# Adjacency load cut to part of its columns, the rest turned by TensorE (graph layers, one core)

## The chip, the cores and the metric

The kernel runs on one core of one Trainium2 chip. The metric is the device time of one execution in microseconds (us).

## The reference

The kernel computes four graph layers over 4096 nodes with 64 features. `adj` is a symmetric 4096x4096 matrix of zeros and ones in float32. Only layer 0 matters here:

```python
a = bernoulli(...); adj = logical_or(a, a.T) or eye      # symmetric, 0 or 1
deg  = adj.sum(axis=0) + 1.0
dinv = rsqrt(deg)
z    = dinv[:, None] * (x @ W)
out  = relu(dinv[:, None] * (adj.T @ z + z) + b)
x    = layernorm(x + out)                                # then layers 1 to 3
```

Layer 1 is an attention of 8 heads with `adj` as its mask, layer 2 a Chebyshev polynomial (three products with `adj`), layer 3 one more product with `adj` and a last norm.

## The kernel before

The 4096 rows of `adj` are 32 row tiles of 128 (T = 32). All of `adj` is kept in SBUF as one byte an element (`adj8`, 128 x 32 x 4096, the float8 code of one is the byte 56) and serves all four layers. It is loaded once, in layer 0, from HBM in float32.

The load: SyncE issues 64 transfers (L383 to L387), two halves of 2048 columns to a row tile, 1 MB each, into six staging buffers (`stage`, three row tiles deep). A buffer is loaded again when it has been cast.

The casts: ACT casts the first half of row tile j (`cast_half`, L502), DVE the second (L933). Each cast also sums its half along the row into `deg2`. DVE adds both sums (`degree`, L939), ACT takes the root (L508), DVE the reciprocal (L944), `dinv`. All this is in the order j = 0 to 31 on both engines. Among it DVE copies the four groups of x @ W out of PSUM (L968, in rows 0 to 3) and, behind row 8, builds the attention weights (`score_weights`, L948).

POOL (L446 to L462) scales one row tile of x @ W by `dinv`, splits it into three bfloat16 parts (`z_part`, two buffers), signals `z_ready`, and in two more operations prepares what L738 adds for the node itself.

TensorE (L741 to L754) takes the row tiles in the same order. For row tile j it adds the loop term of row tile j - 1 (L738, two matmuls), then for each of the 32 column tiles it uses the 128x128 block `adj8[:, j, it]` as weights and the three parts of z, 64 columns each, as moving data: 96 matmuls (L747). The sums stand in banks 0 to 3 for the whole layer; banks 4 to 7 serve the transposes and products at the start and are not used from then to the end of the layer. All row steps are unrolled. Behind row 31 comes `keep_busy` (L766), which marks the end of this stage in the trace, and then the norm, the features and the attention.

The order of work on each engine is written out by hand; semaphores tie the engines together.

## Time and profile before

| | |
|---|---|
| time, median of 3 runs | 1120.23 us (1119.61 to 1123.01) |
| the profiled execution, its own time | 1119.85 us |
| its span, first to last instruction | 1118.1 us |
| mean granted TensorE clock | 0.88 |
| TensorE matmuls, busy | 838.7 us |
| DVE, busy | 943.4 us |
| ACT, busy | 906.5 us |
| POOL, busy | 88.2 us |
| read from HBM | 85.79 MB |

The profile is one execution. Its page gives the busy time of each engine, 40 slices of the span with the busy share in tenths, the DMA queues and the chain of work that ended last. PE is TensorE's matmuls, PEld its weight loads. In the views by instruction a line of the kernel (L747) names a group, "out<-in" its tiles, and the brackets behind a time tell how long the engine had been idle and what ended that. "issue" there is idle time for which the profile shows no one to wait for. The granted clock is 1.00 at 2.4 GHz and 0.50 at 1.2 GHz.

### The profile page before, as it was taken

To read this page: it belongs to the slowest core of one execution; us is meant where nothing else is said; L and a number is where in the kernel's file an instruction comes from. 1 tells how busy PE (TensorE), PEld (TensorE's weight loads), DVE (VectorE), ACT (ScalarE), POOL (GpSimd) and SP (SyncE) were. 2 spreads that over 40 slices of the span, in tenths; PEclk is the share of its full clock that TensorE was granted. 3 is DMA by queue.
4 is the path that set the end of the run, shared out by engine and by line. 5 is a ranking of instruction groups with operands and counts; after the bars stand their busy time and mean duration, and the time that the engine had idled before them with its cause. 6 is when DMAs were issued, how large, how long until landed. Compare 5 with 4: busy or idle time off the path is not lost.

```text
span 1118.1 us, 37721 instructions
## 1 busy us (share of the span) xinstructions
PE 838.7 (75%) x16966; PEld 763.0 (68%) x16966; DVE 943.4 (84%) x1050; ACT 906.5 (81%) x514; POOL 88.2 (8%) x270
## 2 busy tenths in 40 slices
PE   4877776566766666775767755767569999999996
PEld 4777775466766666775767755667558888887885
DVE  3564556799999999999999999999977776779898
ACT  3444434799999999999999998999958787887885
POOL 1443432000000000000000004010000000000000
PEclk7988988789798797888888877988879999999999
DMA  9999991400202002001010020010000000000001
GB/s 329 416 415 417 416 417 52 174 3 3 77 3 78 4 4 77 3 3 79 3 77 3 4 79 3 3 45 3 2 1 1 1 1 1 1 1 1 1 6 33
DMA packets 21745, 90.50 MB, mean 81 GB/s; under 512 B 11217, under 2 KB 11473, under 8 KB 12369
## 3 DMA queue, kind: packets, MB, share of 16 engines
q1 hardware_dynamic: 20688, 87.82, 19.8%
q8 instruction: 142, 2.33, 0.9%
q10 hardware_dynamic: 896, 0.20, 0.1%
q14 instruction: 19, 0.15, 0.0%
HBM read 85.79 MB, written 2.23 MB: 79 GB/s over the span
## 4 chain that ended last, share of the span: by engine, by line
DVE 30%; PE 25%; ACT 16%; issue 14%; DMA 13%; SPq 1%; DVEq 0%; ACTq 0%; POOL 0%; POOLq 0%
PE bank L863 17%; DMA big<-in_adj_dram 13%; ACT big L614 10%; DVE big L1086 9%; DVE big L1095 7%; ACT low L614 5%; PE bank L826 3%; DVE ring L1190 2%; DVE adj L936 2%; PE bank L877 2%; DVE low L1065 1%; DVE low L1086 1%; PE bank L874 1%; PE bank L834 1%; DVE low L1074 1%
## 5 line engine op out<-in xcount | busy, mean ns | idle before, releaser
L614 ACT ACTIVATE big<-big,low 128x4096 fp8e4<-128x4096 f32 x108 | 394.6, 3696 | 13.8 <-PE bank L826 11.6
L826 PE MATMUL bank<-low,big 128*128 128x54 bf16 x6656 | 243.7, 197 | 143.7 <-DVE big L1086 133.7
L826 PEld LDWEIGHTS bank<-low,big 128*128 128x128 fp8e4 x6656 | 222.7, 103 | 154.2 <-issue 153.2
L1086 DVE TENSOR_TENSOR big<-big,adj 128x1024 int32<-128x1024 int32 x208 | 254.1, 1245 | 6.7 <-ACT big L614 4.0
L863 PE MATMUL bank<-ring,rhs 128*128 128x512 f32 x1024 | 247.2, 396 | 4.9 <-DVE ring L1190 2.4
L637 ACT ACTIVATE ring<-adj 128x2048 fp32r<-128x2048 fp8e4 x114 | 212.9, 1910 | 34.1 <-PE bank L863 33.9
L1095 DVE TENSOR_SCALAR big<-big,low 128x4096 uint8<-128x4096 f32 x100 | 234.5, 2345 | 1.3 <-DVE low L1112 0.7
L863 PEld LDWEIGHTS bank<-ring,rhs 128*128 128x128 f32 x1024 | 189.3, 189 | 48.3 <-DVE ring L1190 6.5
L1190 DVE CAST ring<-adj 128x2048 fp32r<-128x2048 fp8e4 x142 | 171.2, 1223 | 37.5 <-PE bank L863 36.9
L614 ACT ACTIVATE low<-big,low 128x4096 fp8e4<-128x4096 f32 x48 | 177.3, 3693 | 0.0
L834 PE MATMUL bank<-low,adj 128*128 128x54 bf16 x4096 | 173.7, 198 | 2.8 <-issue 2.3
L834 PEld LDWEIGHTS bank<-low,adj 128*128 128x128 fp8e4 x4096 | 147.6, 103 | 4.1 <-issue 4.0
L936 DVE TENSOR_SCALAR_CACHE_REDUCE adj<-big 128x2048 uint8<-128x2048 f32 x32 | 73.1, 2286 | 76.9 <-DMA big<-in_adj_dram 76.7
L747 PE MATMUL bank<-low,adj 128*128 128x64 bf16 x3072 | 111.3, 203 | 5.5 <-issue 5.3
L747 PEld LDWEIGHTS bank<-low,adj 128*128 128x128 fp8e4 x3072 | 110.5, 106 | 6.2 <-issue 6.1
L826 PE MATMUL bank<-low 128*128 128x54 bf16 x1536 | 53.4, 193 | 45.9 <-DVE low L1086 44.8
L510 ACT ACTIVATE root<-deg 128x1 f32<-128x1 f32 x32 | 6.5, 203 | 94.1 <-DVE deg L942 94.1
L826 PEld LDWEIGHTS bank<-low 128*128 128x128 fp8e4 x1536 | 48.6, 101 | 49.3 <-issue 48.8
L505 ACT ACTIVATE adj<-big 128x2048 uint8<-128x2048 f32 x32 | 60.6, 1895 | 6.6 <-DMA big<-in_adj_dram 6.6
L1086 DVE TENSOR_TENSOR low<-low,adj 128x1024 int32<-128x1024 int32 x48 | 58.7, 1223 | 1.6
L738 PE MATMUL bank<-low,ident 128*128 128x64 f32 x64 | 14.4, 307 | 35.1 <-POOL low L458 35.1
L468 POOL MEMSET low<- 128x512 f32 x1 | 0.5, 524 | 452.7 <-DVE low L1118 452.7
(140 smaller groups left out, 547.2 us busy)
## 6 DMA issues: line engine op xcount, KB each, us to landing
big<-in_adj_dram SPq DMA_DIRECT2D x64, 1024.0 KB, 12.7
big<-scratch_rows SPq DMA_DIRECT2D x7, 2048.0 KB, 8.3
big<-scratch_rows SPq DMA_DIRECT2D x3, 512.0 KB, 3.9
feat<-in_x_dram SPq DMA_DIRECT2D x2, 512.0 KB, 5.7
scratch_x<-big SPq DMA_DIRECT2D x4, 256.0 KB, 2.8
big<-scratch_x SPq DMA_DIRECT2D x1, 1024.0 KB, 5.8
out_dram<-feat SPq DMA_DIRECT2D x8, 128.0 KB, 2.0
low<-in_L_gnn_weight_dram SPq DMA_DIRECT2D x8, 16.0 KB, 2.5
```

The lines of the kernel that those rows point to most:

```text
L505: nc.scalar.activation(adj8[:, j, 0:NH], stage[2 * j % STAGES], ACT.Copy, scale=ONE_FP8, accum_out=deg2[:, 0, j:j + 1])\
L614: nc.scalar.activation(mask[k % RING].bitcast(FP8), s_row[e], ACT.Sigmoid, bias=k_cur[:, k:k + 1], scale=STEP, saturate=False).then_inc(cm ...
L637: nc.scalar.activation(slot(n), slot_source(n), ACT.Copy).then_inc(conv_act, 1)
L747: last = nc.tensor.matmul(bank[it // 8][:, (it % 8) * F:(it % 8 + 1) * F], adj8[:, j, it * P:(it + 1) * P].bitcast(FP8), z_part[:, j % 2, ...
L826: last = nc.tensor.matmul(bank[SUM_BANKS[e][it // PER_BANK]][:, c0:c0 + C3], m8[:, it * P:(it + 1) * P], g[:, jt, e, :, :].rearrange("p q ...
L834: last = nc.tensor.matmul(bank[4 + t // 2 % 2][:, t % 2 * C3:(t % 2 + 1) * C3].rearrange("p (m c) -> p m c", c=D + 1), adj8[:, j, t * P:(t ...
L863: last = nc.tensor.matmul(bank[c][:, :], rhs[:, j, :, :].rearrange("p e f -> p (e f)"), slot(n)[:, a, 512 * b:512 * (b + 1)], start=(j == ...
L877: last = nc.tensor.matmul(bank[c][:, k * P + a * F:k * P + (a + 1) * F], moved[:, m % 2, (2 * k + a) * P:(2 * k + a + 1) * P], fold[:, 0 i ...
L936: v.tensor_scalar(adj8[:, j, NH:2 * NH], stage[h % STAGES], ONE_FP8, 0.0, ALU.mult, ALU.add, accum_out=deg2[:, 1, j:j + 1]).then_inc(stage ...
L1086: v.tensor_tensor(m32, m32, a32, ALU.bitwise_and).then_inc(mask_ready, 1)
L1095: v.tensor_scalar(mask[k % RING].bitcast(U8), s_row[e], n_cur[:, k:k + 1], ONE_FP8, ALU.is_gt, ALU.mult)\
L1190: v.tensor_copy(slot(n), slot_source(n)).then_inc(conv_dve, 1)
```

## The change

The matrix is symmetric, so a block below the diagonal is the transpose of one above it. Row tiles 0 to 3 are loaded whole, 4 to 11 from column 512 on, 12 to 31 from column 1536 on; ACT and DVE still take one half each of what is loaded. The blocks left out, 8 x 4 + 20 x 12 = 272, come from row tiles that are already in SBUF: four blocks make a "turn" (i, q), where TensorE multiplies `adj8[:, 4q + r, i]` for r = 0 to 3 with an identity in bfloat16 into one PSUM bank (4 to 7 in turn) and ACT (even turns) or DVE (odd ones) casts the bank into `adj8[:, i, 512q : 512q + 512]` and sums it along the row. The degree of a row tile is the sum of two to five such parts, so it waits for its turns.

`plan_turns` spreads the 68 turns over the row steps. With the numbers given it puts four into each of the steps 2 to 18 and none elsewhere: step 2 has (4,0) to (7,0), step 10 (12,2) to (15,2), step 18 (30,2) and (31,0) to (31,2). They are issued behind the column tiles 3, 7, 11 and 15 of the step. In step s ACT and DVE first cast the row tile that becomes known there, s + 1 for s up to 10 and s + 2 from 11 on, and then leave the turns of step s.

Besides: POOL has four buffers of z and from row tile 22 on works on two row tiles at once; `score_weights` and two of the product copies stand ahead of DVE's first cast; ACT copies all transposes ahead of its own.

```diff
+LEAD = [1] * 11 + [2] * 21
+TURNS_OF_STEP = 4
+WIDTHS = (0, 4), (4, 8), (12, 20)
+
+def first_block(j):
+    return max(first for first, rows in WIDTHS if j >= first)
+
+def plan_turns(t, quad):
+    known_at = [next(s for s in range(t) if s + LEAD[s] >= i) for i in range(t)]
+    pending, plan = [], []
+    for s in range(t):
+        loaded = s + LEAD[s]
+        before = s - 1 + LEAD[s - 1] if s else -1
+        for q in range(t // quad - 1):
+            if before < quad * q + quad - 1 <= loaded:
+                pending += [(i, q) for i in range(quad * q + quad, t) if first_block(i) > quad * q]
+        pending.sort()
+        due = sum(known_at[i] <= s + 1 for i, q in pending)
+        n = max(due, TURNS_OF_STEP)
+        plan.append(pending[:n])
+        pending = pending[n:]
+    return plan
...
+        def half_of_row(j, c):
+            w = (N - first_block(j) * P) // 2
+            return slice(N - (2 - c) * w, N - (1 - c) * w)
...
-                sp.dma_start(stage[h % STAGES], adj_t[j][:, c * NH:(c + 1) * NH]).then_inc(stage_loaded[h % STAGES], 16)
+                cols_of = half_of_row(j, c)
+                sp.dma_start(stage[h % STAGES][:, 0:cols_of.stop - cols_of.start], adj_t[j][:, cols_of]).then_inc(stage_loaded[h % STAGES], 16)
...
-            for j in range(T):
-                u, t = j % 2, slice(j, j + 1)
+            for j, n in [(j, 1) for j in range(SINGLE)] + [(j, 2) for j in range(SINGLE, T, 2)]:
...
-                pool.wait_ge(rows_free, j + 3)
-                pool.wait_ge(dinv_ready, j + 1)
+                pool.wait_ge(rows_free, j + n)
+                pool.wait_ge(dinv_ready, j + n)
...
+            def leave_turned(n):
+                i, q = TURNS[n]
+                act.wait_ge(turned, n + 1)
+                nc.scalar.activation(adj8[:, i, QW * q:QW * (q + 1)], bank[4 + n % 4][:, :], ACT.Copy,
+                                     scale=ONE_FP8, accum_out=deg_part[:, i, 2 + q:3 + q]).then_inc(turn_left_act, 1)
...
+            for s in range(T):
+                for j in rows_known(s):
+                    if j == 0:
+                        continue
+                    if j == T - 4:
+                        act.wait_ge(prod_done, GROUPS)
+                    cast_half(j)
+                    root_of_degree(j)
+                for n in range(TURNS_BY_STEP[s], TURNS_BY_STEP[s + 1]):
+                    if n % 2 == 0:
+                        leave_turned(n)
...
+            def turn(n):
+                i, q = TURNS[n]
+                if n == 0:
+                    pe.wait_ge(turner_ready, 1)
+                    pe.wait_ge(tr_copied, GROUPS)
+                    pe.wait_ge(prod_copied, GROUPS)
+                pe.wait_ge(stage_read_act, QUAD * (q + 1))
+                pe.wait_ge(stage_read_dve, QUAD * (q + 1))
+                if n >= 4:
+                    pe.wait_ge(turn_left_dve if n % 2 else turn_left_act, (n - 4) // 2 + 1)
+                for r in range(QUAD):
+                    last = nc.tensor.matmul(bank[4 + n % 4][:, r * P:(r + 1) * P], adj8[:, QUAD * q + r, i * P:(i + 1) * P].bitcast(FP8), turner,
+                                            start=True, stop=True)
+                last.then_inc(turned, 1)
...
+                    here = len(TURN_PLAN[j])
+                    for n in range(min(here, it * here // HALF), min(here, (it + 1) * here // HALF)):
+                        turn(TURNS_BY_STEP[j] + n)
...
+                turns = turns_of_row(j)
+                if turns >= 1:
+                    dve.wait_ge(turn_left_act, (turns + 1) // 2)
+                if turns >= 2:
+                    dve.wait_ge(turn_left_dve, turns // 2)
+                v.tensor_reduce(deg[:, j:j + 1], deg_part[:, j, 0:2 + first_block(j) // QUAD], AX_X, ALU.add).then_inc(deg_ready, 1)
...
+            score_weights()
+            copy_product(0)
+            copy_product(1)
+            for s in range(T):
+                for j in rows_known(s):
+                    if j == T - 4:
+                        dve.wait_ge(prod_done, GROUPS)
+                    cast_half(j)
+                    if j == 0:
+                        copy_product(2)
+                    degree(j)
+                    inverse_root(j)
+                    if j == 0:
+                        copy_product(3)
+                for n in range(TURNS_BY_STEP[s], TURNS_BY_STEP[s + 1]):
+                    if n % 2 == 1:
+                        leave_turned(n)
```

## Rows read from the trace of the kernel before

**Rows 1.** The page: DMA's busy tenths and GB/s in 40 slices; a queue.

```profile
DMA  9999991400202002001010020010000000000001
GB/s 329 416 415 417 416 417 52 174 3 3 77 3 78 4 4 77 3 3 79 3 77 3 4 79 3 3 45 3 2 1 1 1 1 1 1 1 1 1 6 33
...
q8 instruction: 142, 2.33, 0.9%
```

**Rows 2.** Order of time, end of the stage: start us, us, engine, line.

```profile
174.83 2.29 DVE L936 TENSOR_SCALAR_CACHE_REDUCE adj<-big 128x2048 uint8<-128x2048 f32 x1 [1.99 <-DMA big<-in_adj_dram]
...
185.37 2.32 PE L766 MATMUL bank<-adj 128*128 128x512 fp8e4 x10
```

**Rows 3.** Waits, 20 to 186 us: us in total, times, longest.

```profile
ACT root L510 <- DVE deg L942: 91.4, 31, 4.5
DVE adj L936 <- DMA big<-in_adj_dram: 62.3, 30, 3.6
```

**Rows 4.** Order of time, a middle row (tile 16), all engines.

```profile
98.47 2.29 DVE L936 TENSOR_SCALAR_CACHE_REDUCE adj<-big 128x2048 uint8<-128x2048 f32 x1 [1.98 <-DMA big<-in_adj_dram]
...
101.29 0.16 DVE L946 RECIPROCAL dinv<-root 128x1 f32<-128x1 f32 x1 [0.27 <-ACT root L510]
...
103.46 2.29 DVE L936 TENSOR_SCALAR_CACHE_REDUCE adj<-big 128x2048 uint8<-128x2048 f32 x1 [2.00 <-DMA big<-in_adj_dram]
...
104.43 2.96 PE L747 MATMUL bank<-low,adj 128*128 128x64 bf16 x96
104.53 0.32 POOL L462 TENSOR_TENSOR low<-low 128x64 f32<-128x64 f32 x1 [0.18 <-POOL low L461]
```

**Rows 5.** Order of time, TensorE's matmuls in rows 0 to 7.

```profile
25.38 4.24 PE L747 MATMUL bank<-low,adj 128*128 128x64 bf16 x96
...
32.39 0.86 PE L747 MATMUL bank<-low,adj 128*128 128x64 bf16 x24 [0.42 <-issue]
...
38.78 4.24 PE L747 MATMUL bank<-low,adj 128*128 128x64 bf16 x93 [1.56 <-issue]
...
43.11 1.13 PE L747 MATMUL bank<-low,adj 128*128 128x64 bf16 x33
44.98 2.01 PE L747 MATMUL bank<-low,adj 128*128 128x64 bf16 x63 [0.74 <-issue]
...
47.99 1.97 PE L747 MATMUL bank<-low,adj 128*128 128x64 bf16 x62
51.13 1.15 PE L747 MATMUL bank<-low,adj 128*128 128x64 bf16 x34 [1.16 <-issue]
...
52.98 2.85 PE L747 MATMUL bank<-low,adj 128*128 128x64 bf16 x92
57.27 0.29 PE L747 MATMUL bank<-low,adj 128*128 128x64 bf16 x4 [1.44 <-issue]
```

**Rows 6.** DMA queues, 32.4 to 36.2 us, then 36.2 to 37.4.

```profile
q1 hardware_dynamic: 221, 1.61, 102.3%
...
q8 instruction: 1, 0.02, 5.6%
```

**Rows 7.** Order of time, DVE: product copy; first and last of `score_weights`.

```profile
17.77 0.69 DVE L968 COPY low<-bank 128x512 f32<-128x512 f32 x1
...
59.93 0.20 DVE L955 TENSOR_TENSOR low<-low 64x64 f32<-64x64 f32 x1
...
62.13 0.29 DVE L959 COPY low<-low 128x256 f32<-128x256 f32 x1
```

**Rows 8.** The last attention weight: its issue, and us to landing.

```profile
5.41 0.45 ACTq L493 DMA_DIRECT2D low<-in_L_gnn_att_neigh_dram  x1
...
low<-in_L_gnn_att_neigh_dram ACTq DMA_DIRECT2D x1, 32.0 KB, 9.4
```

**Rows 9.** Busy time and granted clock, 93 to 99 us; TensorE's row.

```profile
93.00:99.00 6.00, 4.67 (x81) 4.67 (x82) 3.15 (x5) 2.44 (x5) 2.85 (x11) 0.50 1.01 418
...
94.81 5.26 PE L747 MATMUL bank<-low,adj 128*128 128x64 bf16 x96
```

More of the change, by code:

```diff
@@ L43, in on_dve @@
     return (k + 1) * part // whole > k * part // whole
+LEAD = [1] * 11 + [2] * 21
[17 more added lines that the diff above has]
+        pending = pending[n:]
+    assert not pending
+    return plan
 class Chain:
@@ L252, in graph_layers, with turns_of_row, rows_known @@
         block = ctx.enter_context(nc.Block())
+        QUAD, SINGLE = 4, 22
+        QW = QUAD * P
+        TURN_PLAN = plan_turns(T, QUAD)
+        TURNS = [turn for turns in TURN_PLAN for turn in turns]
+        TURNS_BY_STEP = [sum(len(turns) for turns in TURN_PLAN[:s]) for s in range(T + 1)]
+        def half_of_row(j, c):
+            w = (N - first_block(j) * P) // 2
+            return slice(N - (2 - c) * w, N - (1 - c) * w)
+        def turns_of_row(j):
+            return max((n + 1 for n, (i, q) in enumerate(TURNS) if i == j), default=0)
+        def rows_known(s):
+            return range(0 if s == 0 else s + LEAD[s - 1], min(T, s + LEAD[s] + 1))
         SUM_BANKS = (2, 3, 0, 1), (6, 7, 0, 1)
@@ L456, in _ @@
[L456 to L462 removed]
+                chain.do(nc.gpsimd.tensor_copy(part[:, :, 0, :], xw[:, t, :]))
```

74 lines of the change are left out of this document (36 added, 38 removed).

## Prediction, made before the changed kernel was run

> **What bounds the kernel now.** I read the page first. Its 40 slices show the adjacency load: for the first sixth of the span the DMA engines are full at 415 to 417 GB/s, and afterwards they are idle [rows 1]. The change touches only this stage, from the start to the last row step of layer 0, which ends where `keep_busy` begins, at 185.4 us [rows 2]. What follows is the same code and is shifted as a whole, so only the end of this stage is worked out.
>
> Next, the list of waits between 20 and 186 us. DVE waits 62.3 us for adjacency data, and ACT waits 91.4 us for DVE's degrees [rows 3]. The data is late and the engines are not. The time-ordered view of one middle row shows the order inside a row [rows 4]: DVE casts the second half at 98.47 as soon as it has landed, the degree, root and reciprocal end at 101.45, POOL splits z, and the adjacency matmuls of row 16 start at 104.43, 6.0 us after the landing. The next landing comes 4.99 us after the one before. The last row lands at 174.83 and TensorE finishes it at 185.4, 10.6 us on [rows 2]. So the load is the bound now.
>
> The last view is TensorE alone, rows 1 to 7 [rows 5], where its idle time is not all waiting for z. There are four stops "issue" in the middle of a row, ended at 38.78, 44.98, 51.13 and 57.27. Between one and the next lie 93+2+33 = 128, 63+2+62 = 127 and 34+2+92 = 128 matmuls, each with its weight load: 256 instructions each time, every 6.2 us. The instruction queue carried 2.33 MB in 142 packets, 16.4 KB each [rows 1]. Nothing of it moved between 32.4 and 36.2 us, and one packet did between 36.2 and 37.4 [rows 6]. TensorE had begun the block at 32.39 [rows 5], so the code for the next one waited about 3.9 us behind adjacency packets, moved, and was used at 38.78. I conclude that TensorE's code comes in blocks of 256 instructions, one fetched while the one before runs, and that under a full load a block takes 6.2 us. A row of the old kernel is 98 matmuls with their weight loads and a wait, 197 instructions, 4.8 us at that rate, just under the 4.99 us of a landing. It is hidden today; any code that is added to a row is not.
>
> **What goes.** 272 blocks of 128x128 f32 are 17.8 MB. At 417 GB/s that is 42.7 us of load. Rows 0 to 3 still take 5.0 us each, rows 4 to 11 take 7/8 of it, 4.4 us, and rows 12 to 31 take 5/8, 3.1 us.
>
> **What is added on each engine**, in each of the row steps 2 to 18 (68 turns, four a step):
> - TensorE: 16 matmuls of 128 columns. At full clock 96 matmuls of 64 columns take 2.96 us, 31 ns each [rows 4], and ten of 512 columns take 2.32 us, the last 0.38 us being the latency of one, so 216 ns each [rows 2]. Between them 128 columns cost 57 ns; the outer bounds are 31 ns and 2 x 31. A step gains 0.9 us (0.5 to 1.0) and goes from 3.3 to 4.2 us of work. Its code grows by 32 instructions and about one separate wait a turn, to 233.
> - DVE: the cast of 1280 in place of 2048 elements falls from 2.29 to about 1.5 us, and two leaves of 512 elements come in at the 0.69 us of the copy from a bank [rows 7]. From cast to reciprocal 98.47 to 101.45 is 3.0 us [rows 4]; the new sum is 3.0 - 0.8 + 1.4 = 3.6 us a step (4.2 for rows 4 to 11, under their 4.4).
> - ACT: cast about 1.3, two leaves at 0.6 plus a read of the accumulator, root 0.2: about 3.0 us. POOL: from the reciprocal's end at 101.45 to the end of its last operation (104.53 + 0.32) 3.4 us for a single row [rows 4]; a pair is at worst two. Neither is above TensorE's 4.2 us.
> - The start: `score_weights` (2.5 us, [rows 7]) now stands first on DVE and waits for the last attention weight, which lands 9.4 us after its issue at 5.41, so at 14.8 [rows 8]. The first cast is behind it and two copies of 0.69: it starts at 18.7 and not at 15.56, and the first reciprocal ends at about 22.3, z at 25.0. TensorE was in row 0 only from 25.4 on [rows 5], since it had to make the last products first, so this costs nothing. Row 1 ended with the stop that its code set, at 32.39, and 24 matmuls; the code up to there is the same, so row 2 keeps its start of 33.1 [rows 5]. The added GpSimd copy of the identity lies before its first wait that matters.
> - A new loop. Turns of step s must be left by ACT and DVE before row s+2's degree (s+3's from step 11 on). It is 2.7 us to the last turn, 0.9 for its leave, 2.1 cast, 0.9 to the reciprocal, 2.6 on POOL: 9.2 us over two steps, 4.6 each, in steps 2 to 10; over three steps 3.0, which decides nothing.
>
> **Where the bound goes.** With the load at 3.1 to 4.4 us a row, the slowest per row becomes TensorE: its own work at 4.2 us, or its code. At 6.2 us a block, 233 instructions take 5.6 us. I expect the block's time to fall as the load eases: its part that is waiting, 3.7 us, is spent behind adjacency packets, which shrink from 8 KB to 7 and 5 KB, and from step 4 on the load itself is no longer full because the casts are tied to the turns. My estimate is 2.3 us of waiting behind 5 KB packets and the 2.5 us of the rest, 4.8 us a block at full load. The number that no row shows is this fall; its ends are 6.2 (no fall) and no limit at all (the code always in time, 3.3 or 4.2 us a row).
>
> The Trainium skill says in "Runtime: NRT & Kernel Launch", section "Instruction fetch mechanics", that code is refilled in blocks of 256 instructions while the block before runs, and that this cost is mostly hidden. The trace agrees with the block size and not with "hidden": four stops of 0.7 to 1.6 us. By that rule alone rival B below would be the forecast.
> "DMA: Bandwidth & Descriptors", section "Queues, rings and completion order", has each engine of the DMA switch between queues after a whole packet; that would make the wait go with the bytes of what is ahead, the shape I assume. No row here shows smaller packets.
>
> **The sum.**
> - Row 2 starts: 33.1.
> - Rows 2 and 3, load full, 5.6 each: 44.3.
> - Rows 4 to 10, 7 KB packets, a block at 5.4 to 5.7 and the loop of 4.6 with a stop in it, 5.2 each: 80.7.
> - Rows 11 to 18: work 4.2, code 233/256 x 4.8 = 4.4; 4.4 each: 115.9.
> - Rows 19 to 31, no turns. Row 20 is the last one tied to a turn; the buffers hold three rows more, so rows 24 to 31 are still to load, 25 us, until 141. While this lasts a row takes 197/256 x 4.8 = 3.7 us, seven rows: 141.8. The other six at 3.3: 161.6.
> - TensorE's clock: it fell to half (1.2 of 2.4 GHz) after idle stretches, as between 93 and 99 us, where the granted clock was 0.50 and a row took 5.26 us [rows 9]. With fewer waits I take one or two such falls, 1.6 us in all: 163.2.
>
> The stage ends at 163.2 for 185.4: 22.2 us less. The profiled execution took 1119.85 us around its span of 1118.1, 0.4 us under the median 1120.23. Forecast: 1119.85 - 22.2 = 1097.6 us. Its own range is 1091 to 1104, from 5.0 to 5.6 in rows 4 to 10, 4.2 to 4.7 in rows 11 to 18, and zero to three falls of the clock.
>
> **The rivals.**
> - B: the code is always in time. For: there is no such stop after 57.27, and the load is lighter. Against: after 57.27 a row needs only 197 instructions in 5 us, which stays under the limit. Rows 2 to 10 at the loop's 4.6, rows 11 to 18 at 4.2, rows 19 to 31 at 3.3: 33.1 + 41.4 + 33.6 + 42.9 = 151.0. Time 1085.5.
> - C: a block takes 6.2 us whenever the load runs, whatever the packets' size, because it waits for a number of packets and not for bytes. Rows 4 to 10 at 5.5, rows 11 to 18 (load three quarters full) at 5.1, rows 19 to 31 five and a half at 4.8 and the rest at 3.3: 44.3 + 38.5 + 40.8 + 26.4 + 24.8 = 174.8. Time 1109.
> - D, the slow one: 6.2 us a block up to the end, so that the added code costs more than the saved load gives. 17 steps of 233 and 13 of 197 instructions are 25.5 blocks, 158 us, and the stage ends at 191.2: time 1125.7. It decides from (185.4 - 33.1)/25.5 = 5.97 us a block on. Against: at the end the DMA is idle.
> - E: the whole 42.7 us is saved, 1077. TensorE's 17 x 0.9 us would have to be hidden, and before rows 12 on there is no room: its floor is B.
> - That the turns don't replace the load can be left out: the slices of the DMA would stay as they are.
>
> **Chances.** Forecast 0.50; B 0.20; C 0.17; D 0.05; E 0.03; something unforeseen in the new waits 0.05. The range reaches from B to C: 1084 to 1112, which leaves out D, E and the unforeseen. This kernel's measurement can't tell less than 0.3%, 3.4 us, from no change. Faster by more than that: 0.92. Within it 0.04, slower 0.04.
>
> **What would show it.** The DMA's full slices end near 141 us. TensorE's stops "issue" lie 256 instructions apart in steps 2 to 18 and their distance falls from 6.2 to under 5 us (B: no stops; C: 6.2 throughout while the load runs). DVE waits little for adjacency data in steps 4 to 18 and much for TensorE's turns. Steps 11 to 18 take 4.2 to 4.7 us, steps 19 to 25 3.7. `keep_busy` starts near 163. The prediction is wrong if a step of the middle takes DVE or ACT longer than TensorE, or if the granted clock stays at half through several rows.

## The result: 1110.2 us, less than half of the forecast gain

The changed kernel takes 1110.19 us in the median (five executions, 1109.41 to 1114.1), against 1120.23 before: a ratio of 0.9915, interval 0.9894 to 0.9937. It is faster by 10.0 us, where 22.2 were forecast (1097.6). The profiled execution took 1111.98 us around a span of 1110.2, with a mean granted clock of 0.897.

The page of the changed kernel (the DMA engines' busy tenths and GB/s in 40 slices, and one of the costliest groups, the casts that empty a turned bank):

```profile
DMA  9988850400202002001010020010000000000001
GB/s 334 391 298 292 290 232 4 174 3 2 79 3 79 3 3 79 3 20 61 3 78 4 3 79 2 3 45 3 2 1 1 1 1 1 1 1 1 1 5 34
...
L1032 DVE TENSOR_SCALAR_CACHE_REDUCE adj<-bank 128x512 uint8<-128x512 f32 x34 | 23.3, 688 | 28.3 <-PE bank L822 28.3
```

Against [rows 1], the adjacency load no longer runs at 415 to 417 GB/s but at 290 to 300 in the slices after the second. There are fewer bytes, and they don't finish early in proportion: the last ones land at 156.15 us, where the prediction had 141, because something else now sets the pace.

The list of waits between 20 and 186 us of the changed kernel (us in total, times, longest):

```profile
ACT root L575 <- DVE deg L1043: 45.9, 32, 5.4
DVE adj L1032 <- PE bank L822: 28.3, 27, 3.7
...
ACT adj L570 <- PE bank L822: 22.8, 19, 3.1
PE bank L832 <- issue: 22.7, 17, 3.1
...
DVE adj L1025 <- DMA big<-in_adj_dram: 12.0, 11, 2.0
```

In [rows 3] DVE waited 62.3 us for adjacency data; now 12.0. In their place DVE and ACT wait 28.3 and 22.8 us for the banks that TensorE turns (L822), and TensorE waits 22.7 us for "issue" in its adjacency matmuls (L832) and 4.1 us in its turns (L822), idle time for which the profile shows neither data nor a semaphore. For z, from POOL, it waits 3.5 us in all.

TensorE alone in order of time, at some of its stops and row starts in steps 1 to 19 (start us, us, line, count, idle time before and its releaser; L807 is the loop term with which a row begins):

```profile
31.87 0.86 PE L832 MATMUL bank<-low,adj 128*128 128x64 bf16 x24 [0.41 <-issue]
32.57 0.41 PE L807 MATMUL bank<-low,ident 128*128 128x64 f32 x2
...
38.12 0.54 PE L832 MATMUL bank<-low,adj 128*128 128x64 bf16 x13 [1.68 <-issue]
...
44.58 0.20 PE L832 MATMUL bank<-low,adj 128*128 128x64 bf16 x1 [2.00 <-issue]
...
82.11 0.41 PE L807 MATMUL bank<-low,ident 128*128 128x64 f32 x2
...
92.82 1.55 PE L832 MATMUL bank<-low,adj 128*128 128x64 bf16 x26 [3.07 <-issue]
...
117.49 0.48 PE L832 MATMUL bank<-low,adj 128*128 128x64 bf16 x11 [1.84 <-issue]
...
123.38 0.38 PE L822 MATMUL bank<-low,adj 128*128 128x128 bf16 x4 [1.47 <-issue]
...
126.15 0.41 PE L807 MATMUL bank<-low,ident 128*128 128x64 f32 x2
```

The stops are those of [rows 5], and now they go on through the whole load. Their distance can be counted in the trace, where TensorE's weight loads, matmuls and separate waits all have records: 256 instructions from the stop at 31.87 to the one at 38.12, and 255 to 257, or a multiple of that, from each such stop to the next (two stops of under 0.5 us at the first turn of a step, at 56.05 and 78.77, are of another kind). From 31.87 to the last long stop (152.65, below) there are 20 such blocks in 120.8 us, 6.04 us each; in [rows 5] it was 6.2. Two of the 20 began without a stop (at 80.66 and 85.13).

The end of the stage, from the last landing on, TensorE and DVE:

```profile
152.65 1.21 PE L832 MATMUL bank<-low,adj 128*128 128x64 bf16 x36 [2.14 <-issue]
...
156.15 1.49 DVE L1025 TENSOR_SCALAR_CACHE_REDUCE adj<-big 128x1280 uint8<-128x1280 f32 x1 [0.95 <-DMA big<-in_adj_dram]
...
158.29 0.41 PE L807 MATMUL bank<-low,ident 128*128 128x64 f32 x2
158.54 2.96 PE L832 MATMUL bank<-low,adj 128*128 128x64 bf16 x96
161.34 0.41 PE L807 MATMUL bank<-low,ident 128*128 128x64 f32 x2
...
176.84 2.32 PE L854 MATMUL bank<-adj 128*128 128x512 fp8e4 x10
```

The last data lands at 156.15, and from there the stops are gone: a row takes 161.34 - 158.29 = 3.05 us. `keep_busy` (L854) starts at 176.84, 8.5 us before the 185.37 of [rows 2]. What follows the stage is unchanged: 1118.1 - 185.4 = 932.7 us of span before, 1110.2 - 176.8 = 933.4 after. (In the profiled executions below it takes 932 to 939 us, so two times can differ by some us that don't come from the stage.)

### The profile page after: what moved, and what is told of

It is laid out like the page before. It is cut to its first block, busy times and chain, and to the rows that moved or that the text cites. A ratio compares the mean times of both kernels' runs of the same rounds, so it can differ in the third digit from the quotient of the medians.

```text
span 1110.2 us, 38423 instructions
## 1 busy us (share of the span) xinstructions
PE 840.4 (76%) x17238; PEld 769.3 (69%) x17238; DVE 946.0 (85%) x1118; ACT 914.0 (82%) x582; POOL 81.4 (7%) x231
## 4 chain that ended last, share of the span: by engine, by line
DVE 37%; PE 31%; issue 14%; ACT 10%; DMA 1%; DVEq 1%; POOL 0%; ACTq 0%; SPq 0%; POOLq 0%
PE bank L951 17%; DVE big L1206 12%; DVE big L1197 12%; PE bank L832 6%; ACT big L683 5%; ACT low L683 3%; DVE ring L1301 2%; PE bank L965 2%; PE bank L914 2%; DVE low L1176 1%; DVE low L1197 1%; PE bank L962 1%; DVE low L1185 1%; PE bank L822 1%; PE bank L861 1%
## 5 line engine op out<-in xcount | busy, mean ns | idle before, releaser
L914 PE MATMUL bank<-low,big 128*128 128x54 bf16 x6656 | 240.5, 197 | 146.5 <-DVE big L1197 145.2
L832 PE MATMUL bank<-low,adj 128*128 128x64 bf16 x3072 | 115.6, 197 | 25.9 <-issue 22.7
L832 PEld LDWEIGHTS bank<-low,adj 128*128 128x128 fp8e4 x3072 | 108.7, 101 | 27.9 <-issue 24.5
L914 PE MATMUL bank<-low 128*128 128x54 bf16 x1536 | 52.1, 193 | 49.4 <-DVE low L1197 49.3
L1025 DVE TENSOR_SCALAR_CACHE_REDUCE adj<-big 128x1280 uint8<-128x1280 f32 (+2 forms) x32 | 54.9, 1714 | 12.0 <-DMA big<-in_adj_dram 12.0
L1032 DVE TENSOR_SCALAR_CACHE_REDUCE adj<-bank 128x512 uint8<-128x512 f32 x34 | 23.3, 688 | 28.3 <-PE bank L822 28.3
L563 ACT ACTIVATE adj<-big 128x1280 uint8<-128x1280 f32 (+2 forms) x32 | 46.2, 1445 | 0.2 <-DMA big<-in_adj_dram 0.2
L570 ACT ACTIVATE adj<-bank 128x512 uint8<-128x512 f32 x34 | 20.1, 592 | 22.9 <-PE bank L822 22.8
```

The costliest lines, as they stand in the source:

```text
L563: nc.scalar.activation(adj8[:, j, cols_of], stage[2 * j % STAGES][:, 0:cols_of.stop - cols_of.start], ACT.Copy, scale=ONE_FP8, accum_out=d ...
L832: last = nc.tensor.matmul(bank[it // 8][:, (it % 8) * F:(it % 8 + 1) * F], adj8[:, j, it * P:(it + 1) * P].bitcast(FP8), z_part[:, j % 4, ...
L914: last = nc.tensor.matmul(bank[SUM_BANKS[e][it // PER_BANK]][:, c0:c0 + C3], m8[:, it * P:(it + 1) * P], g[:, jt, e, :, :].rearrange("p q ...
L1025: v.tensor_scalar(adj8[:, j, cols_of], stage[h % STAGES][:, 0:cols_of.stop - cols_of.start], ONE_FP8, 0.0, ALU.mult, ALU.add, accum_out=de ...
L1032: v.tensor_scalar(adj8[:, i, QW * q:QW * (q + 1)], bank[4 + n % 4][:, :], ONE_FP8, 0.0, ALU.mult, ALU.add, accum_out=deg_part[:, i, 2 + q: ...
```

## Experiments

"The stage" is again the part up to `keep_busy`. Each kernel was timed beside the kernel before on its chip; ratios are against that. Where a difference in us to the changed kernel is given, it is one of medians, 1110.19 being the changed kernel's, and differences of under 3 us are not read. One thing blurs them: the last attention weight lands anywhere between 9.7 and 17.3 us, and where `score_weights` stands first TensorE's row 0 begins 10 to 12 us after it (20.5 to 29.2).

### Code or work: two pads on the old kernel

The forecast rests on TensorE's code being fetched in blocks of 256 instructions. The old kernel, where nothing else is changed, can say whether instructions or time on TensorE are what is short. The first pad adds 60 instructions a row with hardly any work, the second adds 0.9 us of work with 8 instructions.

```diff
+                    if j >= 2 and it % 5 == 3:
+                        for r in range(5):
+                            nc.tensor.matmul(bank[4][:, 2 * r:2 * r + 2], adj8[:, j, r * P:(r + 1) * P].bitcast(FP8), z_part[:, j % 2, 0, 0:2],
+                                             start=True, stop=True)
```

> The kernel before with 30 more matmuls of 2 columns in each of the row steps 2 to 31, into a bank nobody reads: 60 instructions and about 0.8 us of work a row, where TensorE idled 1.7 us a row. Nothing is left out. Theory 'code' (a block of 256 instructions takes 6.2 us to fetch while the load is full): a row takes 257/256 x 6.2 = 6.2 us and not 5.0 while the load runs, 22.6 rows by 173 us, the other 7.4 at about 4.1: the stage ends near 203, 18 us later. Theory 'work' (only the matmuls' own time counts): 4.1 us of work a row still fit into 5.0, at most 1 us later.

```diff
+                    if j >= 2 and it in (3, 7, 11, 15):
+                        nc.tensor.matmul(bank[4][:, :], adj8[:, j, 0:P].bitcast(FP8), adj8[:, j, 0:512].bitcast(FP8), start=True, stop=True)
```

> The kernel before with 4 more matmuls of 512 columns in each of the row steps 2 to 31: 8 instructions and 0.86 us of work a row, the work of four turns. Nothing is left out. Theory 'code': 205/256 x 6.2 = 5.0 us a row, still level with the load: 0 to 2 us later. Theory 'work': 4.1 us a row fit into 5.0, at most 1 us later. Together with the padding by small matmuls it separates the count of instructions from their work.

Measured: the code pad 1139.74 us, ratio 1.0168 (1.0143 to 1.0194), stage end 201.52; the work pad 1122.34, ratio 1.0004 (0.9991 to 1.0017), stage end 183.98. TensorE in the kernel with the code pad, in order of time (three stops in a row):

```profile
51.33 0.49 PE L747 MATMUL bank<-low,adj 128*128 128x64 bf16 x11 [2.18 <-issue]
...
57.49 0.51 PE L747 MATMUL bank<-low,adj 128*128 128x64 bf16 x12 [0.82 <-issue]
...
63.66 0.52 PE L747 MATMUL bank<-low,adj 128*128 128x64 bf16 x12 [2.21 <-issue]
```

A step of the padded kernel has 197 + 60 = 257 instructions and takes 57.49 - 51.33 = 6.16 and 63.66 - 57.49 = 6.17 us, with a stop at the same place of every row. It is bound by instructions at 256 in 6.2 us. The small matmuls' own work is not what costs: behind the load, where the stops are gone, a step of this kernel takes 3.8 us. And 0.9 us of work a row costs nothing. For a full load the mechanism is shown.

### Fewer instructions in the turns

If code is what bounds the changed kernel, the same turns with fewer instructions must give time back. The first version turns a bank with one matmul of 512 columns in place of four of 128 (408 instructions less, the transposing itself left out). The second keeps all results: it waits for the casts only where a turn is the first to need them and adds the loop term in 5 calls instead of 32, about 200 instructions less.

```diff
-                for r in range(QUAD):
-                    last = nc.tensor.matmul(bank[4 + n % 4][:, r * P:(r + 1) * P], adj8[:, QUAD * q + r, i * P:(i + 1) * P].bitcast(FP8), turner,
-                                            start=True, stop=True)
+                last = nc.tensor.matmul(bank[4 + n % 4][:, :], turner, adj8[:, QUAD * q, N - QW:N].bitcast(FP8), start=True, stop=True)
```

> The changed kernel where a turn is one matmul of 512 columns (identity as weights, a row of the adjacency as moving data) and not four of 128. The waits, the leaves, the load and TensorE's time in matmuls are the same; 6 instructions a turn are gone, 408 in all. It leaves out the transposing: the blocks are filled with other ones and zeros. Theory 'code': 408/256 blocks of about 6.0 us, 9.6 us earlier than the changed kernel, some 1100 us. Theory 'turns' (the matmuls' work, or the ring of turn, leave, degree, z, turn): no change, 1110.

```diff
-            def add_loop(j):
+            def add_loop(j0, j1):
...
-                pe.wait_ge(loop_ready, j + 1)
-                return nc.tensor.matmul(bank[j // 8][:, (j % 8) * F:(j % 8 + 1) * F], ident[:, :], xw[:, j, :],
-                                        start=False, stop=(j == T - 1), skip_group_check=True)
+                pe.wait_ge(loop_ready, j1)
+                return nc.tensor.matmul(bank[j0 // 8][:, (j0 % 8) * F:(j0 % 8 + j1 - j0) * F], ident[:, :],
+                                        xw[:, j0:j1, :].rearrange("p a f -> p (a f)"),
+                                        start=False, stop=(j1 == T), skip_group_check=True)
...
-                pe.wait_ge(stage_read_act, QUAD * (q + 1))
-                pe.wait_ge(stage_read_dve, QUAD * (q + 1))
+                if all(q > p for i, p in TURNS[:n]):
+                    pe.wait_ge(stage_read_act, QUAD * (q + 1))
+                    pe.wait_ge(stage_read_dve, QUAD * (q + 1))
...
-                if j >= 1:
-                    add_loop(j - 1)
+                if j in (9, 17, 25):
+                    add_loop(j - 9, j - 1)
+                if j == T - 1:
+                    add_loop(T - 8, T - 1)
```

> The changed kernel with about 200 instructions less on TensorE and the same result: the two waits of a turn for its source rows only where they are new (3 of 68 turns), and the loop term added for eight rows at once, in 5 matmul calls and not 32. Theory 'code': 200/256 x 6.0 = 4.7 us earlier, 1105.5. Theory 'work': the matmuls lose about 1 us, 1109.

Measured: one matmul a turn 1101.91 us, ratio 0.9808 (0.9779 to 0.9838), stage end 167.65; fewer waits and calls 1101.99, ratio 0.9851 (0.9814 to 0.9887), stage end 166.50, last landing 147.32. The first is 8.3 us less than the changed kernel for 408 instructions, or 1.6 blocks, which at 6.04 us is 9.6. The second is 8.2 us less for 0.8 blocks, which is 4.7; so it gave more than its instructions account for. The rest is in the blocks, which themselves got shorter: 19 of them from the stop at 39.94 to that at 147.24, 5.65 us each, where the changed kernel's 19 from 38.12 to 152.65 took 6.03. (With one matmul a turn, 18 blocks from 39.56 to 147.40 took 5.99 each.) Why they got shorter is not shown; the interval of this kernel is also wide, 0.7%. The first version agrees with code as the bound in size, the second in direction.

### No load beside the code

The other half of the claim is that it is the load that makes the code late. Here all instructions of the changed kernel remain, and only an eighth, or half, of each row's columns is loaded; the casts read them 8 or 2 times, so the results are not the reference's. (An eighth of the adjacency is 6.2 MB of 49.3; the expectation below has 6.3 of 50.3.)

```diff
-                sp.dma_start(stage[h % STAGES][:, 0:cols_of.stop - cols_of.start], adj_t[j][:, cols_of]).then_inc(stage_loaded[h % STAGES], 16)
+                w = (cols_of.stop - cols_of.start) // 8
+                sp.dma_start(stage[h % STAGES][:, 0:w], adj_t[j][:, cols_of.start:cols_of.start + w]).then_inc(stage_loaded[h % STAGES], 16)
...
-                nc.scalar.activation(adj8[:, j, cols_of], stage[2 * j % STAGES][:, 0:cols_of.stop - cols_of.start], ACT.Copy,
+                w = (cols_of.stop - cols_of.start) // 8
+                nc.scalar.activation(adj8[:, j, cols_of].rearrange("p (a c) -> p a c", a=8),
+                                     stage[2 * j % STAGES][:, 0:w].unsqueeze(1).to_broadcast([P, 8, w]), ACT.Copy,
```

> The changed kernel that loads only an eighth of the columns it should and casts them eight times over: the same instructions on every engine, the same widths of cast, 6.3 MB and not 50.3 MB of adjacency. It leaves out seven eighths of the loading. Theory 'code waits behind adjacency packets': the stops within a row nearly vanish, row steps 2 to 18 take 4.2 to 4.6 us and steps 19 to 31 take 3.1, the stage ends at 143 to 151, time 1076 to 1085. Theory 'the added work and the ring of turns bound it': still over 5 us a row in steps 2 to 18, the stage ends after 165.

The second kernel has 2 in place of each 8 of this diff:

> The changed kernel that loads half the columns it should and casts them twice over: 25 MB of adjacency, half of the loading is left out, all engines' instructions stay. With an eighth of the load (1075.1) no code was late; with all of it (291 GB/s, four fifths of the rate at which the load is full) a block took 6.0 us. Theory 'gaps' (a block of code waits some 4 us if it is asked for while a transfer is running and 0.3 us if the DMA engines are idle just then): with the engines idle more than half the time most blocks are in time, 1076 to 1085. Theory 'any load' (one transfer in flight now and then is enough): blocks stay near 6 us, over 1100.

Measured: with an eighth 1075.09 us, ratio 0.9583 (0.9567 to 0.9599), stage end 139.83; with half 1081.89, ratio 0.9629 (0.9597 to 0.9662), stage end 148.35. Busy times in stretches (PE, PEld, DVE, ACT, POOL, then granted clock, DMA share, GB/s): first the eighth, then two stretches of the half, then the same two of the changed kernel.

```profile
100.00:120.00 20.00, 20.00 (x647) 20.00 (x644) 16.45 (x39) 13.40 (x31) 11.84 (x35) 1.00 0.27 70
```

```profile
60.00:80.00 20.00, 18.40 (x524) 18.07 (x522) 16.51 (x42) 14.66 (x36) 11.07 (x41) 1.00 0.56 182
...
100.00:120.00 20.00, 17.30 (x537) 17.05 (x533) 15.85 (x39) 13.00 (x28) 10.64 (x34) 1.00 0.77 255
```

```profile
60.00:80.00 20.00, 14.77 (x404) 14.19 (x401) 12.99 (x29) 11.03 (x26) 6.86 (x26) 1.00 0.85 287
...
100.00:120.00 20.00, 15.52 (x437) 15.23 (x437) 11.02 (x31) 10.46 (x27) 8.71 (x32) 1.00 0.78 258
```

With an eighth of the bytes TensorE doesn't stop once for code, and the stage ends 37 us earlier than in the changed kernel, with the same code (3.7 us of it lie ahead of row 2). With half of them TensorE does 524 matmuls in the stretch where the changed kernel does 404. Its only stops for code are these four:

```profile
55.33 0.28 PE L825 MATMUL bank<-low,adj 128*128 128x128 bf16 x2 [0.97 <-issue]
...
68.30 0.38 PE L825 MATMUL bank<-low,adj 128*128 128x128 bf16 x4 [0.77 <-issue]
...
114.30 2.93 PE L835 MATMUL bank<-low,adj 128*128 128x64 bf16 x95 [1.09 <-issue]
...
120.24 3.52 PE L835 MATMUL bank<-low,adj 128*128 128x64 bf16 x65 [1.85 <-issue]
```

The two long ones follow where the DMA share had risen from 0.56 to 0.77. So the block's time does fall with a lighter load, as the forecast assumed, but hardly at the 258 to 318 GB/s (share 0.78 to 0.88) to which the changed kernel's load eases; with 182 (0.56) it does. The mean rate isn't all that decides: from 100 to 120 us the half has 255 GB/s and TensorE does 537 matmuls, the changed kernel 437 beside 258.

### Is it the size of the packets, or how much is queued ahead?

The forecast took 4.8 us a block, because the adjacency packets shrink from 8 KB to 7 and 5 KB. Four versions change what stands ahead of a code packet. The first cuts each transfer in two, so that packets are half as large and twice as many:

```diff
-                sp.dma_start(stage[h % STAGES][:, 0:cols_of.stop - cols_of.start], adj_t[j][:, cols_of]).then_inc(stage_loaded[h % STAGES], 16)
+                w = (cols_of.stop - cols_of.start) // 2
+                for k in range(2):
+                    sp.dma_start(stage[h % STAGES][:, k * w:(k + 1) * w],
+                                 adj_t[j][:, cols_of.start + k * w:cols_of.start + (k + 1) * w]).then_inc(stage_loaded[h % STAGES], 16)
```

> The changed kernel with each half of a row tile loaded by two transfers of half its columns, so that an adjacency packet has 2.5 to 4 KB and not 5 to 8 KB; the bytes and the order are the same. Theory 'count' (code waits behind a number of packets): the wait of 3.4 to 4.4 us before a block of code halves, a block takes about 4.3 us, TensorE's own work of 4.2 us a row is the limit: about 15 us earlier, 1095. Theory 'bytes' (it waits behind what is queued or for a time, whatever the size of the packets): a block stays at 6.0 us, 1110.

The second and third let SP issue a half only when the half three, or two, before it has landed (the third reads `2` for each `3`):

```diff
+                if h >= 3:
+                    sp.wait_ge(stage_loaded[(h - 3) % STAGES], 16 * ((h - 3) // STAGES + 1))
```

> The changed kernel where half h of the load is issued only when half h - 3 has landed. With two in flight the load was starved (245 to 290 GB/s). Theory 'queue': with three the load is hardly starved and the wait for code is shorter than with six: up to 10 us earlier. Theory 'fixed': 1110, or later by what the load still lacks.

> The changed kernel with one more wait on SyncE: half h of the load is issued only when half h - 2 has landed, so that at most two transfers are in flight and not six. Theory 'queue' (TensorE's code waits behind all adjacency packets that are queued): a block falls from 6.0 us to under 5, TensorE comes to 4.2 to 4.7 us a row, 10 to 20 us earlier, as long as two in flight feed the load. Theory 'fixed' (the wait for code does not go with what is queued, as long as anything is): blocks stay at 6 us and the time stays at 1110, or rises if the load is starved.

The fourth splits every transfer in 104 and 24 partitions, to leave some DMA engines less loaded:

```diff
+                for rows in (slice(0, 104), slice(104, P)):
+                    sp.dma_start(stage[h % STAGES][rows, 0:cols_of.stop - cols_of.start], adj_t[j][rows, cols_of]).then_inc(stage_loaded[h % STAGES], 16)
```

> The changed kernel with each half loaded as 104 and 24 partitions: these divide by 13 and 12, so by the Trainium skill (DMA: Bandwidth & Descriptors, section 'Why a DMA increments its semaphore by 16 and not by 1') the transfers use the lowest 13 and 12 of the 16 DMA engines; the load can reach 8/10 of 417, 334 GB/s, over the 290 it used. Theory 'own queue' (a block of code goes through one DMA engine and waits behind that engine's adjacency packets): if it is one of the three left free, the stops vanish and the time falls by 15 us or more; if not, the time stays at 1110 to 1115 and the engine is one of the thirteen. Theory 'shared' (the wait is in memory or in what all engines share): 1110 to 1115 as well.

Measured: split 1110.55 us, ratio 0.9899 (0.9876 to 0.9921), stage end 176.16; three in flight 1109.69, 0.9902 (0.9875 to 0.9929), 174.92; two in flight 1134.0, 1.0116 (1.0091 to 1.014), 196.97; the partition split 1178.6, 1.0524 (1.0502 to 1.0545), 236.79. TensorE's waits for code, 20 to 186 us, in the split one and then with three in flight:

```profile
PE bank L835 <- issue: 17.6, 12, 2.5
...
PE bank L825 <- issue: 4.3, 5, 2.0
```

```profile
PE bank L834 <- issue: 19.4, 14, 3.0
...
PE bank L824 <- issue: 2.8, 2, 2.0
```

The changed kernel has 22.7 + 4.1 us of them (0.7 of it not at the end of a block); with packets half as large 21.9, with three halves in flight 22.2. Neither moved the time by an amount that can be told. The sums differ by 5 us because other waits (for z and for casts) took the place of some stops at the start; the blocks don't: the 18 from the stop of step 4 on (44.58 to 152.65 in the changed kernel, 44.24 to 151.97, 44.94 to 150.24) take 6.00, 5.99 and 5.85 us each.

The packets of TensorE's code have records of their own (queue q8), so the wait can be read directly. In the changed kernel a block was begun at 85.13, and from 84 to 90 us there was adjacency traffic and no code packet (the only queue row of that stretch):

```profile
q1 hardware_dynamic: 375, 1.74, 96.9%
```

It came at 90.36, took 0.93 us, and TensorE went on at 92.82. In every run the next block begins 1.2 us or more behind the end of its packet, 1.3 to 1.6 where the changed kernel stopped for it. How long the code packet waits after the block before it was begun, for the blocks between 30 and 150 us that began with a stop (mean rates from 60 to 140 us):

| kernel | GB/s | blocks | wait of the code packet, mean (range), us |
|---|---|---|---|
| before | 416 | 5 | 3.74 (3.56 to 3.90) |
| changed | 293 | 18 | 3.63 (2.22 to 4.45) |
| transfers split | 299 | 14 | 3.55 (2.12 to 4.33) |
| three in flight | 303 | 12 | 3.60 (1.51 to 5.03) |
| two in flight | 265 | 5 | 2.37 (1.62 to 3.08) |
| fewer instructions, late weights (below) | 344 | 12 | 2.85 (1.05 to 3.96) |
| half of the load | 167 | 3 | 2.59 (1.88 to 3.51) |

So the wait doesn't fall with the packets' size, from 8 KB to 2.5 KB: this is the assumption that failed. Nor does it with three halves in flight for six. With two in flight it is shorter, over five blocks.

The other two starve the load, so their times are poor tests. DVE's wait for adjacency data with two in flight, and then in the partition split, where the load reached 229 GB/s between 60 and 140 us:

```profile
DVE adj L1027 <- DMA big<-in_adj_dram: 57.0, 26, 3.6
```

```profile
DVE adj L1026 <- DMA big<-in_adj_dram: 98.7, 31, 9.4
```

Two in flight lost 24 us to data that came late. The partition split was to tell whether a code packet waits behind its own DMA engine's queue or behind all of them, and it can't. Its DMA share between 60 and 140 us is 0.82, near the 13/16 of thirteen engines, at 229 GB/s where the expectation had up to 334; the load was the bound. Its code packets still waited up to 5.1 us there, which fits an engine among the thirteen and a wait shared by all alike.

### Load earlier, or less of it turned

The load is tied to the row steps, since a buffer is free only once its row is cast, and the casts stand behind the turns. One rival to "code" is that this tie holds the load back and with it the stage. Here a table lets the casts run ahead of their row steps as fast as buffers allow:

```diff
+        CAST_UNTIL = [1, 2, 3, 4, 5, 6, 7, 9, 10, 12, 13, 15, 17, 19, 21, 22, 24, 26, 28, 29, 31] + [31] * 11
+
+        def rows_cast(s):
+
+            return range(0 if s == 0 else CAST_UNTIL[s - 1] + 1, CAST_UNTIL[s] + 1)
...
                 for j in rows_known(s):
-                    if j == T - 4:
-                        dve.wait_ge(prod_done, GROUPS)
-                    cast_half(j)
+                    if j in rows_cast(s):
+                        cast_half(j)
...
+                for j in rows_cast(s):
+                    if j in rows_known(s):
+                        continue
+                    if j == T - 4:
+                        dve.wait_ge(prod_done, GROUPS)
+                    cast_half(j)
```

> The changed kernel with the casts no longer tied to the row steps of TensorE: in step 8 row tile 10 is cast, in step 12 row 17, in step 20 row 31, while degrees, turns and leaves stay in their steps. The load then runs full (118 us) and ends near 131 us, not at 154. Theory 'code': blocks take 6.0 us until 131 and are in time from there on, where the rows take 3.3 to 4.2 us: the stage ends near 171 and not 176.8, 5 us earlier, 1105. Theory 'load' (TensorE waits for rows): more than 15 us earlier. Theory 'nothing else counts': 1110.

Measured: 1114.06 us, ratio 0.9932 (0.9912 to 0.9952), 3.9 us more than the changed kernel. In the profiled execution the last data landed at 141.90, 14 us earlier, and the stage ended at 177.86, 1.0 later; row 0 had begun 2.15 us later, so from there on this version was 1.1 us quicker. (Another 1.8 us of its longer span lie behind the stage and were not followed.) From its stop at 40.54 to that at 141.36 there are 16 blocks in 100.8 us, 6.3 us each; the changed kernel's 16 from 38.12 to 133.58 take 5.97. From 60 to 140 us the DMA moved 370 GB/s in place of 293, and each block took longer: the data that came 14 us earlier brought 1 us at most. The last landing doesn't set the stage's end.

Next, a version on top of the one with fewer instructions: `score_weights` goes back behind step 8, where it doesn't hold DVE's first cast.

```diff
-            score_weights()
             copy_product(0)
...
+                if s == 8:
+                    score_weights()
```

> The kernel with fewer instructions (1102.0), with score_weights put back behind row 8 on DVE. In the runs so far TensorE's row 0 began between 21.8 and 27.3 us, always 10 to 11 us after the attention weights had landed (10 to 17 us). Theory 'start': the first cast no longer waits for them, row 0 begins at 21 to 22, 1 to 4 us earlier than the kernel with fewer instructions: 1098 to 1101. Theory 'no cost' (the prediction's): the same 1102, because TensorE's code for row 2 isn't there sooner.

Measured: 1099.57 us (five executions, 1097.89 to 1101.26), ratio 0.9812 (0.9799 to 0.9825); stage end 161.62, last landing 144.51. This computes all that the reference does and is the fastest of the versions that do, 21.6 us under the kernel before that was timed beside it (1121.22). Against the version without the move it is 2.4 us less, with overlapping intervals. In the profiled executions row 0 began 5.4 us earlier (21.94 for 27.30) and the stage ended 4.9 earlier.

Then fewer turns on top of that: rows 8 to 31 from column 1024, 208 blocks turned in place of 272, and 4.2 MB more to load.

```diff
-WIDTHS = (0, 4), (4, 8), (12, 20)
+WIDTHS = (0, 4), (4, 4), (8, 24)
```

> The kernel with fewer instructions and late weights (1099.6) where rows 4 to 7 are loaded from column 512 and rows 8 to 31 from column 1024: 208 blocks are turned and not 272, 52 turns and not 68. Row 8 on takes 3/4 of the load and not 5/8, the load is 128 us at full rate and not 118. TensorE has 128 instructions less. Theory 'code': the load had slack between 60 and 120 us (303 to 345 GB/s of 417), so its 10 us mostly fit in, and half a block of code less gives up to 3 us: 1097 to 1100. Theory 'load' (every byte left out is time won): 10 us later, 1110.

And last, the casts ahead on top of it, so that all three ideas stand together (the diff is that of the table above):

> The kernel with fewer instructions and late weights (1099.6) with its casts untied from the row steps as in the run that cast ahead. Theory 'gaps': ending the load sooner makes it full, which takes TensorE's code the gaps it slips through now, so that what is won at the end is lost on the way: within 3 us of 1099.6, as it was without the fewer instructions (stage end 177.9 for 176.8). Theory 'load' (the sooner it ends the better): 5 us or more earlier.

Measured: fewer turns 1107.87 us, ratio 0.9869 (0.9844 to 0.9894), stage end 167.55, last landing 149.33; all three 1108.42, ratio 0.9886 (0.987 to 0.9903), stage end 172.03, last landing 135.44. Both are over 8 us slower than the 1099.57 they build on. The version with fewer turns has 64 matmuls less with their weight loads, and yet TensorE waits more for code. Its waits between 20 and 168 us, after those of its base between 20 and 172:

```profile
PE bank L836 <- issue: 15.6, 12, 2.3
...
PE bank L824 <- issue: 0.7, 1, 0.7
```

```profile
PE bank L836 <- issue: 22.4, 13, 2.6
```

These are 6.1 us more, and the stage ends 5.9 us later, in spite of the instructions saved. What the median lost beyond that lies behind the stage in the profiled execution (938.9 us there, 934.5 in the base) and was not followed.

In stretches (columns as above), the base, then fewer turns, then all three:

```profile
100.00:120.00 20.00, 17.84 (x526) 16.93 (x523) 13.90 (x36) 11.64 (x31) 9.68 (x36) 1.00 0.87 303
```

```profile
100.00:120.00 20.00, 13.20 (x403) 12.32 (x404) 11.12 (x24) 8.77 (x17) 9.98 (x38) 1.00 1.02 409
```

```profile
100.00:120.00 20.00, 15.60 (x431) 14.46 (x426) 14.22 (x33) 13.63 (x33) 8.37 (x31) 1.00 1.02 411
```

At a granted clock of 1.00 in all three, 526 matmuls fit into 20 us beside 303 GB/s, and 403 and 431 beside 409 and 411. Again the mean rate isn't all: the changed kernel did 437 in this stretch beside 258 GB/s. TensorE at the end of the load in the version with all three:

```profile
124.27 3.91 PE L847 MATMUL bank<-low,adj 128*128 128x64 bf16 x128 [0.97 <-issue]
130.47 3.91 PE L847 MATMUL bank<-low,adj 128*128 128x64 bf16 x128 [2.30 <-issue]
```

Between 124.27 and 130.47 there are exactly 128 matmuls and their 128 weight loads, in 6.20 us, of which 3.91 are work. The last data came 9 us earlier than in the base, and the stage ended 10.4 later. Neither theory's size was met: 8.9 us were lost where one allowed 3 and the other had a gain. Its list of TensorE's waits, 20 to 172 us, says where:

```profile
PE bank L847 <- issue: 18.1, 13, 2.3
PE bank L847 <- POOL low L521: 11.2, 5, 5.2
PE bank L835 <- DVE adj L1047: 2.7, 3, 1.0
PE bank L835 <- DVE adj L1040: 2.5, 1, 2.5
PE bank L835 <- ACT adj L569: 1.0, 1, 1.0
PE bank L835 <- ACT adj L576: 0.8, 1, 0.8
```

For code it waits 18.1 us, 1.8 more than the base. For z (L521) it is 11.2, as in the base (11.1). New are 7.0 us in which turns (L835) wait for casts and leaves of DVE and ACT, 1.2 in the base: the casts made ahead now stand in front of the casts (the leaves) that free a bank. These two make 7.6 of the 10.4 us; the remaining 2.8 were not followed.

## Why the prediction was half right

- **The bound after the change: right.** TensorE's code, in blocks of 256 instructions, fetched beside the adjacency load. Shown by the two pads (18.8 us for 60 instructions a row, nothing measurable for 0.9 us of work), by the light load (37 us earlier with the same code) and by the records of the code packets.
- **The step that failed**, in "Where the bound goes": "My estimate is 2.3 us of waiting behind 5 KB packets and the 2.5 us of the rest, 4.8 us a block at full load." A block took 6.04 us on average over the whole load. The term that was wrong is the wait, 3.63 us on average and not 2.3; the rest, 1.0 us for the packet and 1.4 until its first instruction runs, was right. Both reasons given for the fall failed. Smaller packets change nothing (the split transfers); and this kernel's load, eased to 258 to 318 GB/s, changed nearly nothing, while beside the 182 to 201 GB/s of the half load the blocks mostly fitted into TensorE's work. The size of the fall was the number that no row showed, and I put it at 4.8 rather than at the 6.2 of the only rows there were.
- **The sum, term by term**, from the row starts: row 2 at 32.6 (33.1); rows 2 and 3 6.1 us each (5.6); rows 4 to 10 5.3 each (5.2); rows 11 to 18 (126.15 - 82.11)/8 = 5.5 each (4.4), 8.8 us in all; rows 19 to 25 (158.29 - 126.15)/7 = 4.6 each (3.7), 6.2 us in all; the last six 3.1 each (3.3). The clock, 1.6 us as its own term, is inside these. Together 13.6 us on 163.2: 176.8. The two large terms are the two that used 4.8 us a block; of the second, about 1.5 us are the clock and not code (row 25, from 153.69 to 158.29, has no stop and ran at half for most of its time). The low end of the kernel's own range, 1091, doesn't come out of the terms it names, which reach 1093.
- **Rival C** gave the nearest number: "a block takes 6.2 us whenever the load runs, whatever the packets' size", stage end 174.8, 1109 us, measured 176.8 and 1110.2. The number is no proof of its rule. Its reason, that a code packet waits for a number of packets, is refuted by the split: with twice the packets in the same bytes the wait was 3.55 us. And a block doesn't take 6.2 us whenever the load runs: in the fastest version 16 blocks from 53.96 to 142.37 took 5.53 each beside a load of 303 to 412 GB/s.
- **Work of a step: right, a little too high.** With an eighth of the load a row step with turns takes 3.94 us in steps 12 to 18 (4.2 predicted), and one without 3.05. The group of DVE leaves has a mean of 688 ns and ACT's 592 ns (0.69, 0.6). The loop of the turns, 4.6 us in steps 2 to 10, is 4.35 in steps 4 to 10 of the light-load version; the changed kernel took 5.3 there.
- **Rival B, the code always in time: right in kind, too high.** It gave a stage end of 151.0 with row 2 at 33.1; the light load gave 139.83 with row 2 at 28.86, and a time of 1075. I had called B the floor; it was too high by 4.2 us in the start, 2.2 in steps 2 to 10, 1.7 in steps 11 to 18 and 3.0 in the rest (3.05 us a row in place of 3.3).
- **The start "costs nothing": not confirmed.** Moving `score_weights` back came with 2.4 us less, which is within the intervals, and with a stage that ended 4.9 us earlier in one execution, as row 0 began 5.4 earlier. Whether the start costs anything on average stays open.
- **The clock:** from row 2 on the granted clock was half (1.2 of 2.4 GHz) in four short stretches, the first from 44.9 us, where 12 matmuls of 64 columns take 0.84 us and not 0.51. I had put one or two of them, and up to three in the range.

```profile
32.82 0.51 PE L832 MATMUL bank<-low,adj 128*128 128x64 bf16 x12
...
44.95 0.84 PE L832 MATMUL bank<-low,adj 128*128 128x64 bf16 x12
```

The Trainium skill, "Runtime: NRT & Kernel Launch", section "Instruction fetch mechanics", calls the cost of crossing a block of 256 instructions mostly hidden. The traces agree with the block, and with "hidden" only without a dense load: no stop beside 70 GB/s, but one in nearly every block of the changed kernel, of up to 3.1 us, beside 258 GB/s and more. The Trainium skill, "DMA: Bandwidth & Descriptors", section "Queues, rings and completion order", has a DMA engine take turns between queues by whole packets. The prediction read that as a wait that falls with the packets of the profile; in the runs here it stayed with packets of 8 KB before, 5 KB after and 2.5 KB in the split version. A packet of the Trainium skill holds several descriptors, and no run here shows whether a packet of the profile is one of these, so this is no test of that rule.

## To carry to other kernels

Count the instructions of the busiest engine beside its work: while transfers fill the DMA engines, an unrolled TensorE stream here got 256 instructions, waits and weight loads among them, in 6.2 us, however little work they were. A change that trades bytes for instructions can therefore pay only in part, as here; take the instructions out first (waits that are implied, calls that can be joined), and don't make the load denser than the data is needed, since data that came 14 us earlier brought 1 us at most. When no row shows how a cost answers to the change, take the value that the rows do show, and leave the improvement to a rival.

## What the hardware showed beyond that

A block took 6.2 us beside 411 GB/s and 6.04 on average beside a load that was at 258 to 318 in most stretches. Beside 182 GB/s it mostly took no longer than the work itself, a row step being 3.94 to 4.5 us. But the mean rate alone doesn't set it: the version with fewer instructions and late weights had shorter waits for code (2.85 us) beside 344 GB/s than the changed kernel (3.63) beside 293. With packets of 8, 5 and 2.5 KB, and with three instead of six halves in flight, the wait was the same. What sets it remains open: whether a code packet waits behind one DMA engine's own queue or for something that all share (the partition split couldn't tell), and why the same mean rate leaves some kernels' code in time and not others'.
